# ScalarE's order in a Mamba tile loop, and attention row maxima by masked copies on ScalarE

### What is the reference?

```python
# Mamba block
proj = einsum(rmsnorm(x), in_proj_w)              # gate 8192 | hid 8192, B 1024, C 1024 | dt 128
hid, B, C = split(silu(causal_conv(hBC, conv_w, conv_b)))
M = (C @ B.T) * exp(segsum(A * dt))
y = M @ (hid * dt) + (off-chunk part) + D * hid
y = groupnorm(y * silu(gate)) * gnorm_w
x = layernorm(x + (x + y @ out_proj_w.T))
# cross attention
scores = einsum(q, k) * HEAD_DIM ** -0.5          # 4 query heads share one key head
x = layernorm(x + softmax(scores) @ v @ Wo)
# FFN: experts tanh, gelu, silu, top 2 of 3
x = layernorm(x + moe(x))
```

### Which lines change?

In the tile loop, ScalarE's tap of the first `hid` tile moves from the front of slot 1 to the back of slot 0, the silu of B goes ahead of the four exponentials of slot 0 and the silu of C stays behind them, and in slots 1 and 5 the silu of `hid` is done ahead of the silu of `gate` and of the weight split between them. In attention the copy to `m_rows` and its four DMAs a head become four ScalarE copies from `odd_ps` straight into `q_st`, one for each query head, each with a per-row scale of 1 on its own three rows and 0 on the others; they stand behind the exponentials 4 (one), 5 (one) and 6 (two). The memsets of these rows on GpSimd go, a mask is loaded early, and the DMA queue no longer waits for the maxima between the loads of queries and of an expert.

```diff
+LATE_TAPS = (1, 5)
...
                 if at.new and s == 0:
                     tap_b(g)
-                elif one:
+                elif one and s != 1:
                     tap_hid(*one)
...
-                if one:
+                if one and s not in LATE_TAPS:
+                    silu_gate(*one)
+                if one and s in LATE_TAPS:
+                    silu_hid(*one)
                     silu_gate(*one)
                 if at.new and not (last and 2 * s + 4 >= HV):
                     split_hi(g, 2 * s + 4)
-                if one:
+                if one and s not in LATE_TAPS:
                     silu_hid(*one)
...
                 if at.new and s == 0:
+                    silu_bc(g, 0)
                     for u in range(4):
                         exps(g, u)
-                    silu_bc(g, 0)
+                    tap_hid(g, 0)
                     silu_bc(g, 1)
...
-            def load_maxima(kv):
-                s = kv % RING
-                sp.wait_ge(m_row_done, kv + 1)
-                for h in range(REP):
-                    rows = slice(ROWS + 3 * h, ROWS + 3 * h + 3)
-                    sp.dma_start(q_st[s][rows, h, :], m_rows[rows, :]).then_inc(max_in, 16)
...
                 load_queries(kv)
-                load_maxima(kv - 1)
                 load_expert(kv - RING)
-            load_maxima(KVH - 1)
+            sp.wait_ge(sc_ready, 8 * (KVH - RING + 1))
             load_expert(KVH - RING)
...
-            for s in range(RING):
-                nc.gpsimd.memset(q_st[s][ROWS:P], 0.0).then_inc(zero_set, 1)
-            pool.wait_ge(zero_set, RING)
...
-            def max_rows(kv):
+            def max_row(kv, s, h):
                 act.wait_ge(mT_ready, kv + 1)
                 rows = slice(ROWS, ROWS + MROWS)
-                nc.scalar.copy(m_rows[rows, :], odd_ps[rows, :]).then_inc(m_row_done, 1)
+                nc.scalar.activation(q_st[s][rows, h, :], odd_ps[rows, :], ACT.Copy, scale=head_mask[rows, h:h + 1]
+                                     ).then_inc(m_row_done, 1)
...
-            max_rows(0)
+            act.wait_ge(early.loaded, 6 * 16)
+            for h in range(REP):
+                max_row(0, 0, h)
 
             def head(kv, s, more=True):
                 for n in range(2, 8):
                     exps(kv, n)
-                    if n == 4 and more:
-                        max_rows(kv + 1)
+                    for h in {4: (0,), 5: (1,), 6: (2, 3)}.get(n, ()) if more else ():
+                        max_row(kv + 1, (s + 1) % RING, h)
...
             def scores(kv, s, n):
                 b, c = divmod(n, CS // P)
                 if n == 0:
-                    pe.wait_ge(max_in, REP * 16 * (kv + 1))
+                    pe.wait_ge(m_row_done, REP * kv + REP)
```

More of the change, by code:

```diff
@@ L87, in __init__ @@
         self.ident = ctx.enter_context(nc.sbuf_tensor("ident", [P, P], F32))
+        self.head_mask = ctx.enter_context(nc.sbuf_tensor("head_mask", [P, REP], F32))
         self.ident_b = ctx.enter_context(nc.sbuf_tensor("ident_b", [P, P], BF16))
@@ L325, in _ @@
             for name, dst in (("wk", early.wk), ("ctxT", early.ctxT), ("wv", early.wv), ("wq", early.wq),
-                              ("ident_b", early.ident_b[:])):
+                              ("ident_b", early.ident_b[:]), ("head_mask", early.head_mask[:])):
                 sp.dma_start(dst, A[name]).then_inc(early.loaded, 16)
@@ L1046, in keys @@
             def keys(b):
-                pe.wait_ge(early.loaded, 5 * 16)
+                pe.wait_ge(early.loaded, 6 * 16)
                 if b == 0:
@@ L1104, in attention_ffn_block @@
                  sc_ps[1][:, 0, :], sc_ps[1][:, 1, :], pv_ps[:], odd_ps[:]]
-        ident, ident_b = early.ident, early.ident_b
+        ident, ident_b, head_mask = early.ident, early.ident_b, early.head_mask
         ctxT, wq = early.ctxT, early.wq
@@ L1125, in attention_ffn_block @@
         q_st = [sb(f"q_st{i}", [P, REP, T], BF16) for i in range(RING)]
-        m_rows = sb("m_rows", [P, T], BF16)
         nmax = sb("nmax", [P, RING, TT, REP])
@@ L1167, in attention_ffn_block @@
         wo_in = sem("wo_in"); expert_in = [sem(f"expert_in{i}") for i in range(2 * NE)]; small_in = sem("small_in")
-        q_out = [sem(f"q_out{i}") for i in range(2)]; max_in = sem("max_in"); zero_set = sem("zero_set"); out_done = sem("out_done2")
+        q_out = [sem(f"q_out{i}") for i in range(2)]; out_done = sem("out_done2")
         xT_ready = sem("xT_ready"); xT_even = sem("xT_even"); xT_odd = sem("xT_odd")
@@ L1237, in _ @@
                 store_queries(kv)
-            sp.wait_ge(zero_set, RING)
-            load_maxima(0)
             for kv in range(6, KVH):
@@ L1248, in _ @@
             sp.dma_start(b2[:], A["b2"].partition_broadcast(P)).then_inc(small_in, 16)
-            load_maxima(1)
             def load_expert(n):
@@ L1594, in max_rows @@
                 if not first:
-                    pe.wait_ge(m_row_done, kv)
+                    pe.wait_ge(m_row_done, REP * kv)
                     pe.wait_ge(attn_done, kv - 1 + 1)
@@ L1630, in turn_pv @@
                 pe.wait_ge(pv_done, kv + 1 + 1)
-                pe.wait_ge(m_row_done, min(kv + 2, KVH) if isinstance(kv, int) else kv + 2)
+                pe.wait_ge(m_row_done, REP * (min(kv + 2, KVH) if isinstance(kv, int) else kv + 2))
                 pe.wait_ge(attn_done, kv + 1)
@@ L1849 @@
     parts["wk"], parts["wv"] = rows_k(wk), rows_k(w["L0_xattn_Wv"])
+    parts["head_mask"] = np.zeros((P, REP), np.float32)
+    for h in range(REP):
+        parts["head_mask"][ROWS + 3 * h:ROWS + 3 * h + 3, h] = 1.0
     parts["wo"] = rows_k(w["L0_xattn_Wo"])
```

### Where does the old version spend its time?

How to read it: one execution, slowest core, us unless ns; L and a number is a source line. 1 busy time by engine, 2 the same in 40 slices (tenths; PEclk the granted TensorE clock), 3 DMA queues, 4 the chain that set the end, 5 groups by cost and what they waited for, 6 DMA issues and landing times. The chain is left out here.

```text
span 1035.9 us, 19058 instructions
## 1 busy us (share of the span) xinstructions
PE 971.9 (94%) x5858; PEld 724.6 (70%) x5858; DVE 829.4 (80%) x1341; ACT 620.1 (60%) x1067; POOL 486.8 (47%) x365
## 2 busy tenths in 40 slices
PE   5589999999999999999999999999999799998997
PEld 4467877878787878778787877888876133336876
DVE  6998979989897997989799888989755777746454
ACT  4587677585757757575866667576632256672320
POOL 1045635644563655465456545545663025563321
PEclk9899999999999999999999999999999689999999
DMA  5555444434443444435344434445202434420001
GB/s 185 175 182 171 148 129 138 155 128 135 147 167 124 139 160 134 141 122 174 113 150 151 162 115 149 142 142 225 72 11 88 102 108 128 128 83 0 2 1 41
DMA packets 44369, 128.52 MB, mean 124 GB/s; under 512 B 6864, under 2 KB 9520, under 8 KB 43184
## 3 DMA queue, kind: packets, MB, share of 16 engines
q1 hardware_dynamic: 44336, 128.11, 37.7%
HBM read 123.40 MB, written 4.59 MB: 124 GB/s over the span
## 5 line engine op out<-in xcount | busy, mean ns | idle before, releaser
L359 POOL TENSOR_TENSOR y_tmp<-y_tmp,gate 128x512 f32<-128x512 f32 x64 | 130.3, 2036 | 222.4 <-DVE y_tmp L698 222.4
L889 PE MATMUL proj_ps<-h_hi,w_hi 128*128 128x512 f32 x568 | 229.9, 405 | 0.6 <-DVE w_lo L649 0.6
L659 DVE SCALAR_TENSOR_TENSOR conv_acc<-proj_ps,conv_w,conv_acc 128x510 f32<-128x510 f32 (+2 forms) x237 | 176.6, 745 | 61.5 <-ACT conv_acc L434 38.0
L889 PE MATMUL proj_ps<-h_hi,w_lo 128*128 128x512 f32 x568 | 222.3, 391 | 0.0
L889 PE MATMUL proj_ps<-h_lo,w_hi 128*128 128x512 f32 x568 | 222.0, 391 | 0.0
L434 ACT ACTIVATE conv_acc<-proj_ps,conv_b,conv_w 128x512 f32<-128x512 f32 x79 | 61.4, 777 | 161.7 <-PE proj_ps L889 161.3
L649 DVE TENSOR_TENSOR w_lo<-w_raw,w_hi 128x512 fp32r<-128x512 f32 x144 | 136.4, 969 | 13.0 <-ACT w_hi L426 13.0
L889 PEld LDWEIGHTS proj_ps<-h_hi,w_lo 128*128 128x128 f32 x568 | 106.9, 188 | 24.0
L889 PEld LDWEIGHTS proj_ps<-h_hi,w_hi 128*128 128x128 f32 x568 | 107.0, 188 | 22.9 <-issue 1.2
L889 PEld LDWEIGHTS proj_ps<-h_lo,w_hi 128*128 128x128 f32 x568 | 107.3, 189 | 20.2
L352 POOL TENSOR_TENSOR off_mat<-off_mat,cb_off 128x512 f32<-128x512 f32 x64 | 82.8, 1294 | 60.6 <-DVE cb_off L725 60.6
(11 more groups left out here) (278 smaller groups left out, 1730.9 us busy)
## 6 DMA issues: line engine op xcount, KB each, us to landing
w_raw<-in_w_main SPq DMA_DIRECT2D x72, 512.0 KB, 3.3
m_mat<-acs_rows SPq DMA_DIRECT2D x64, 512.0 KB, 5.1
wo_raw<-in_w_out SPq DMA_DIRECT2D x32, 512.0 KB, 3.3
off_mat<-exp_acs SPq DMA_DIRECT2D x64, 256.0 KB, 4.2
w<-in_w SPq DMA_DIRECT2D x6, 1024.0 KB, 5.3
early_space<-in_ctxT SPq DMA_DIRECT2D x1, 2048.0 KB, 8.8
k_parts_d<-k_parts SPq DMA_DIRECT2D x6, 256.0 KB, 2.9
k_st<-k_parts_d SPq DMA_DIRECT2D x8, 192.0 KB, 4.6
```

The lines of the kernel that those rows point to most:

```text
L359: nc.gpsimd.tensor_tensor(y_tmp[:, u % 2, :], y_tmp[:, u % 2, :], gate[:, u % 2, :], ALU.mult).then_inc(gated, 1)
L659: ins = nc.vector.scalar_tensor_tensor(acc[:, :, k:], src[:, :, :SEQ - k], conv_w[:, col, KC - 1 - k], acc[:, :, k:], ALU.mult, ALU.add)
L889: ins = nc.tensor.matmul(ps[:], w[:, n % WR, k, :], h[:, k, :], start=k == 0 and i == 0, stop=k == KD - 1 and i == 2)
```

### How fast was the old version?

| what | before |
|---|---|
| median of 3 | 1037.15 us |
| the profiled execution's own time | 1037.66 us |
| its span in the profile | 1035.9 us |
| TensorE busy over the span | 971.9 us (94%) |
| tile loop, 150 to 500 us: PE, DVE, ACT, POOL busy | 343.1, 313.2, 235.9, 189.4 of 350 us |
| 780 to 900 us (most of attention): PE, DVE, ACT busy | 108.8, 86.3, 56.6 of 120 us |
| same stretch: granted TensorE clock | 0.90 of full speed |
| attention exponential, ACT L1363 | 64 x 1025 ns, 42.0 us idle before them |
| head maxima copied, ACT L1359 | 8 x 578 ns |
| maxima DMAs, L1218 | 32, 0.65 us each to issue |

### What happened to the run time?

Change in run time: +0.48%.

The kernel after takes 1041.92 us (median of 5, 1040.36 to 1042.85) against 1037.15 us (5 runs, 1035.06 to 1037.78): a ratio of 1.0048, 95% interval 1.0033 to 1.0063. It is slower by about 5 us. The profiled execution is the fastest of its five (1040.36 us, span 1038.6 us).

What follows compares the result with a forecast made beforehand. TensorE, busy 98% in the tile loop, was taken to bound it. The loop's 13.0 us less 2 taken back by VectorE left 11, attention gave 3.5: 1037.15 - 11 - 3.5 = about 1022.5 us, range 1018 to 1030.

Steps and rivals of the forecast that it cites:

- TensorE's waits for `hid` in slots 1 and 5 go, 13.0 us: Tile loop: waits of 0.85 us in slot 5, eight times, and 0.88 us in slot 1, seven times, end: 13.0 us.
- VectorE, busy 89%, keeps up and takes back 2 us of the loop's gain: Tile loop: VectorE must keep up and is expected to take back 2 us of the 13.0, leaving 11.
- the 11 forecast: Tile loop: net gain of 11 us, from 13.0 us of ended waits with 2 us taken back by VectorE.
- Attention, 3.5 us less: Attention: net gain of 3.5 us, from query waits mostly gone and 1 us counted as lost to the copies.
- The waits for the queries' DMAs, 4.0 us: Attention: with the expert's load queued a head earlier, these 4.0 us mostly go, with some 1 us at first head's scores.
- The copies: Attention: three extra copies a head cost ScalarE 24 x 0.58 = 14 us, but ScalarE idles 0.52 us each step.
- 1 was forecast: Attention: 1 us counted as lost to the extra copies on ScalarE.
- The worst case of the prediction, 1051 us,: Attention's copies put 14 us onto the path and VectorE takes back the whole loop gain: 1051 us; chance of slower 0.04.

### Why was the prediction wrong?

The prediction was 1022.5 us, 1018 to 1030, from a gain of 13.0 us in the tile loop of which VectorE would take back 2, and 3.5 us in attention. The change measured 1041.92 us against 1037.15, slower by about 5 us. **The main cause: in slots 1 and 5 the silu of `hid` was also put ahead of ScalarE's weight split, the late split moved VectorE's `wo_lo` (the low part of the output projection's weights) behind the start of GpSimd's addition of squares, and `wo_lo` took 1.81 us in place of 0.75.** With that addition cut from 512 to 8 columns for the two tiles concerned (the sums leave out the rest), and nothing else changed from after, the kernel took 1023.34 us, 18.6 us less.

- *TensorE's waits for `hid` in slots 1 and 5 go, 13.0 us.* Right in slot 5: its length fell from 11.18 to 10.24 us, 7.0 us over the loop, where 8 x 0.85 = 6.8 were forecast. In slot 1 the wait fell from 0.88 to 0.46 us only; ScalarE came to that slot 0.7 us later, having waited 1.59 us for GpSimd's `y_tmp` in slot 0 in place of 0.68. With the addition cut, slots 0 and 1 together went from 20.53 to 19.81 us, so 0.72 of the 0.88 us were there to be had.
- *VectorE, busy 89%, keeps up and takes back 2 us of the loop's gain.* This is the step that failed. In the loop the change lost 6.7 us where 11 were to be gained, 17.7 us off; what was taken back is 14.3 us in slots 2 and 6, and 3.1 more with the clock. VectorE's busy share could not tell. The prediction looked at who waits for the operation that moves forward and not at who waits for the ones that it passes. It passed the weight split; VectorE works in order, waited 40.9 us for splits over the span in place of 13.0, and `wo_lo`, behind the split in its list, fell on GpSimd's addition. VectorE's `hcd` (made of the transposed `hid`) and GpSimd's `off_mat` (the matrix of the off-chunk part), for which TensorE waits in the next slot, came later, and TensorE gave back 0.77 us in slot 6 for the 0.93 us of slot 5, and 1.3 us in slot 2 for the 0.45 us of slots 0 and 1.
- *That it is the split's place:* with the split ahead of both silus the kernel took 1026.35 us, ratio 0.9895 (0.9879 to 0.9912) to before, and `wo_lo` was 0.74 us again. With the silus in their old order and only the tap and the silu of B moved it took 1033.37 us, 4.3 us less than before, of which attention has 3.2: the moved tap isn't the cause.
- *That it is the collision and not the lateness alone:* with the addition cut to 8 columns VectorE still waited 38.6 us for the split, and the tile loop was 12.1 us shorter than before, against the 11 forecast. Of the time given back only 0.24 us a group was left, in slot 2.
- *The clock.* In two of seven groups of the profiled execution two waits of TensorE, 0.47 or 0.49 us and then 0.97 us, their ends 4.4 us apart, were followed by 3.4 us at 1.2 GHz in place of 2.4, which made slot 2 12.05 us in place of 10.51: 3.1 of the 6.7 us. This was not in the prediction at all. The traces of the kernel before and of the four experiments, which lack the wait of 0.97 us, have no such stretch in the loop behind its first group, though three of them have single waits of 0.85 to 0.95 us in every group. The four other executions of the kernel after had a lower mean clock (0.978 to 0.979 of full speed against 0.983) and took 1.3 to 2.5 us longer. The Trainium skill ("TensorE: Matmul & The Clock Gate", the section on HAM oscillation) describes a kernel whose clock fell again in every pass of its loop, behind a wait for DMA. Here the waits were for other engines, each was under 1 us, and the clock fell in two passes of seven.
- *Attention, 3.5 us less.* Right by the measured time: with the loop order of before the kernel took 1034.47 us, 3.2 us less than before (ratio 0.9968, 0.9959 to 0.9978). The waits for the queries' DMAs, 4.0 us, went with the maxima out of the DMA queue. The copies were under-priced: one takes 0.68 us where 0.58 was assumed, so that the 32 add 17 us to ScalarE's work and not 14, and they came with 2.4 us of waits, where 1 was forecast. With the 0.9 us of waiting for the maxima's DMA 4.9 us of waits went, which leaves 2.5 us, and the profile of that kernel shows 1.5 us behind the loop and 0.5 in it; how much of the 3.2 us is TensorE's clock, which differs between executions, is not settled.
- *The worst case of the prediction, 1051 us,* had VectorE take back the whole gain in the loop and the 14 us of copies come onto the path. The first came and went beyond the whole gain; the second did not come.

### What carries over to other kernels?

Before an operation is moved ahead in an engine's in-order list, look up who waits for each operation that it passes, and give those the price. Where VectorE and GpSimd both work with two SBUF inputs, note in the trace which of the two starts first and by how much: a slot that is safe by half a microsecond is lost by a delay of that size. The trace tells such a pair apart by one operation with two lengths on one shape. How much hangs on one place in such a list: with the split behind the two silus the loop was 6.7 us longer than before the change, with the split ahead of them 9.3 us shorter.

### What did the runs show of the hardware?

`wo_lo`, VectorE's operation with two SBUF inputs on 128x512 f32, takes 0.74 to 0.75 us by itself, and 1.76 to 1.83 us where GpSimd's addition of two SBUF inputs (1.3 us by itself) starts 0.02 to 0.20 us ahead of it. Where `wo_lo` starts first, by 0.15 us, it stays at 0.74 and the addition takes 1.75; first by 0.49 us, the addition takes 1.41. Whatever the head start, `wo_lo` as the second ends 0.55 to 0.56 us after the addition, and the addition as the second 1.13 to 1.16 us after `wo_lo`. So they don't share, they take turns, and who comes second pays. (Once in each trace the two start within 0.01 us of each other, and `wo_lo` pays.) The Trainium skill ("SBUF — State Buffer", the section on the two separate sides of SBUF) says that a VectorE instruction with two SBUF inputs contends with a GpSimd one that reads SBUF, for a port pair held for the whole instruction by whichever is first. The traces agree. In the kernel before, in the six groups between the first and the last, the `wo_lo` of tiles 0, 1, 3, 4 and 5 already took 1.76 to 1.78 us, and those in slots 5 and 1 (tiles 2 and 7) did not, by 0.48 and 0.15 us.

The lower TensorE clock came back in the middle of the loop, after two waits of 0.47 or 0.49 and 0.97 us whose ends are 4.4 us apart, in two groups out of seven with nearly the same waits; why in these two is open.
